# Second bias of experts 0 to 5: weighed and added by GpSimd instead of by products of TensorE

## The chip, the cores and the metric

One core of a Trainium2 chip runs the kernel: one program, one launch. The metric is the device time of an execution in microseconds (us). Engines are named as in the profile: PE is TensorE (its weight loads are PEld), DVE VectorE, ACT ScalarE, POOL GpSimd, SP SyncE. All arrays are fp32 in HBM.

## The reference

x has 3125 rows of 256 features. A graph layer with 50,000 edges comes first, with its residual. Then an expert layer with 8 experts and a capacity of 489 rows each:

```python
x = x + gnn(layernorm(x), edges, ...)
h = layernorm(x)
probs = softmax(h @ gate_w + gate_b);  idx = argmax(probs);  prb = max(probs)
buf[e] = the first 489 rows of h with idx == e
hmid = relu(buf @ w1 + b1[:, None])            # 256 -> 1024
ybuf = hmid @ w2 + b2[:, None]                 # 1024 -> 256
y = ybuf[idx, pos] * prb * kept                # 0 where a row found no place
x = x + nan_to_num(y)
```

The second bias b2 (8 x 256) is added to every row of an expert's result before the row is weighed by its probability.

## The kernel before

The work is tiled by hand; each engine has its own list of instructions, in the order of the code, and semaphores join them. The graph layer takes the first 260 us or so. Then rows are normalized again, their expert is chosen, and GpSimd scatters them into a table in HBM, `dispatched_rows` (L593). The last part goes expert by expert, 492 places for each, as 4 groups of 123 rows (`SP4`).

Products are split to keep fp32's precision: a matrix a is a_hi (rounded) plus a_lo (the rest), and a product is hi x hi + hi x lo + lo x hi. So weights come as w_hi (ScalarE, L732) and w_lo (VectorE, L1475: raw minus w_hi), and the hidden layer as hid_hi (ScalarE, L801) and hid_lo (VectorE, L1544).

PE's list for expert e (L1144 on): `hidden(e)` makes the hidden layer in 8 pieces f of 128, 6 products each (L1115 to L1117), into two banks in turn, so piece f waits until ScalarE has taken piece f-2. `turn_rows(e + 1)` transposes the next expert's rows (L1098). `bias_row` (L1122) opens the result: 4 products of a 40-row selector with b2x, one for each group of rows, which write b2[e] into all 123 rows. Then `add_hidden` (L1129 to L1131) adds 8 pieces x 4 groups x 3 products. The last expert goes group by group.

ScalarE's list in the round of e: for each piece f, hid (L796: relu and first bias) and hid_hi; hid of piece f waits for hid_lo of piece f-2, whose place it takes. Then the next expert's buf_hi and first half of w_hi, then `take_result` of expert e-1 (L804): 4 copies from PE's bank to yb, each scaled by prb, the rows' probabilities. Then the second half of w_hi.

VectorE's list in the round of e: hid_lo of the 8 pieces; after the fourth, w_lo of expert e's second half; after the fifth, prb of expert e-1 (`probabilities`, L1562 and L1563); after the eighth, buf_lo and w_lo of expert e+1's first half; then `finish(e - 1)`: six instructions over all 4 groups (L1572 to L1582) that replace infinities, and add the residual from `tail`; the last of them raises y_ready. In the last round VectorE takes the results of expert 6 itself, in pieces between its hid_lo, and finishes expert 7 group by group.

GpSimd's list: behind the dispatch only the scatters of the finished rows, 4 for each expert (L604), after y_ready. SyncE's list: for each expert, wait for y_ready, load tail (L450), the rows R (L445), and the next raw weights (L440) in two halves, each when the one before has been split.

So in the round of e PE works on expert e, while ScalarE, VectorE and GpSimd bring home expert e-1.

Of the kernel before, what the change touches and what calls it, by code (L numbers as in the profile page):

```python
# [6 lines left out]
ALU = mybir.AluOpType  # L7
# [28 lines left out]
def gnn_then_moe(nc, x, src, dst, conv_w, conv_b, self_w, self_b, gamma, beta,  # L36
                 gate_w, gate_b, w1, b1, w2, b2, out):
    N, D = x.shape
    E = src.shape[0]
    NX, _, F = w1.shape  # L40
# [6 lines left out]
    SP4 = ceil(CAP / 4)  # L47
# [9 lines left out]
    NU = len(PAIRS)  # L57
    GROUP_PAIRS = ((0, 1), (1, 3), (3, 5), (5, 7), (7, 9), (9, 11), (11, 13))
    ROUTES = tuple((PAIRS[a][0], PAIRS[z - 1][1]) for a, z in GROUP_PAIRS)
    BY_POOL = NT - 2  # L60

    TX = NT // XG
# [13 lines left out]
    NSPLIT, SSPLIT = 112, 112  # L76
# [27 lines left out]
    with ExitStack() as ctx:  # L104
# [3 lines left out]
        def sem(name):  # L108
            return ctx.enter_context(nc.semaphore(name))
# [32 lines left out]
        p = Part("a", "a")  # L142
        A = [p.place(f"A{b}", [NP, NT, NP], F32R) for b in range(2)]
        p = Part("oh", "oh")
# [9 lines left out]
        p = Part("y", "y")  # L154
# [21 lines left out]
        p = Part("a", "a")  # L176
# [5 lines left out]
        p = Part("f", "f")  # L182
        h = p.place("h", [NP, HB, D])
        hT_hi = p.place("hT_hi", [128, 2, KD, NP], F32R)
        hT_lo = p.place("hT_lo", [128, 2, KD, NP], F32R)
        p = Part("f", "f")
        dev = p.place("dev", [NP, 2, 2, D])
        acc = p.place("acc", [NP, 2, D])

        p = Part("a", "oh")  # L190
        fx_i = p.place("fx_i", [NP, 2, NCH], I32)
# [9 lines left out]
        p = Part("a", "oh")  # L201
        hid_hi = p.place("hid_hi", [128, KF, SC], F32R)
# [10 lines left out]
        prb = p.place("prb", [SP4, 2, 4])  # L213
        p = Part("y", "y")
# [9 lines left out]
        p = Part("z", "z")  # L224
        R = p.place("R", [SP4, 2, 4, D])
        tail = p.place("tail", [SP4, 2, 4, ROW - D])
        yb = p.place("yb", [SP4, 2, 4, D])
        p = Part("z", "z")
# [6 lines left out]
        def w2_of(a):  # L235
# [102 lines left out]
            sem(s) for s in ("r_turned", "buf_hi_ready", "buf_lo_ready", "hid_done", "hid_relu", "hid_hi_ready",  # L338
                             "hid_lo_ready"))
        exped, probs_ready = sem("exped"), sem("probs_ready")  # L340
        ffn_done, y_copied, y_ready, finish_step = (
            sem(s) for s in ("ffn_done", "y_copied", "y_ready", "finish_step"))
        b2_zeroed, b2_hi_ready, b2_ready = sem("b2_zeroed"), sem("b2_hi_ready"), sem("b2_ready")
# [25 lines left out]
        def split(count, at):  # L369

            return ((0, at), (at, count))
# [27 lines left out]
        @block.sync  # L399
        def _(sp):  # L400
            for c, (v, ready) in enumerate(((dst, dst_ld), (src, src_ld))):
                sp.dma_start(edges[:, c], v.rearrange("(p n) -> p n", p=GRP)).then_inc(ready, 16)
            xt = x.rearrange("(t p) d -> p t d", p=NP)

            def load_x(g):
                for a, z in split(NP, NSPLIT):
                    sp.dma_start(X[a:z, g * TX:(g + 1) * TX, :], xt[a:z, g * TX:(g + 1) * TX, :]).then_inc(x_ld[g], 16)
            for g in range(2):
                load_x(g)
            sp.wait_ge(key_ready, 1)  # L410
            sp.dma_start(keys.rearrange("(p n) -> p n", p=GRP), key[:]).then_inc(keys_stored, 16)
            for g in range(2, XG):
                load_x(g)
            for c, v in enumerate((conv_b, self_b)):
                sp.dma_start(rows[:, c], v.rearrange("(a d) -> a d", a=1).to_broadcast([NP, D])).then_inc(rows_ld, 16)
            sp.dma_start(wg[:], gate_w.rearrange("(k p) e -> p k e", p=128)).then_inc(gate_ld, 16)
            sp.dma_start(b1r[0:NX * KF], b1.rearrange("e (f p) -> (e f) p", p=128)).then_inc(b1_ld, 16)
            for c, v in enumerate((gamma, beta)):
                at = NX * KF + KD * c
                sp.dma_start(b1r[at:at + KD], v.rearrange("(k p) -> k p", p=128)).then_inc(b1_ld, 16)  # L420
            sp.wait_ge(b2_zeroed, 1)
            for a in (0, LO_AT):
                sp.dma_start(b2raw[a:a + NX, 0:D], b2).then_inc(b2_ld, 16)
                sp.dma_start(b2raw[a:a + 1, D:], gate_b.rearrange("(a e) -> a e", a=1)).then_inc(b2_ld, 16)

            sp.wait_ge(consts, NCONST)
            sp.wait_ge(y_hi_ready, NT)
            for e in range(NX):
                rows_of = slots[e * SLOTS:e * SLOTS + SC, :].rearrange("(p j) c -> p j c", j=4)
                for a, z in split(SP4, SSPLIT):  # L430
                    sp.dma_start(rows_of[a:z], empty[a:z].to_broadcast([z - a, 4, ROW])).then_inc(empties_stored, 16)

            def weights(e, first=False):
                sources = (w1[one(e)].rearrange("a (k p) f -> p (a k) f", p=128),
                           w2[one(e)].rearrange("a (k p) d -> p (a k) d", p=128))
                for half, (place, source) in enumerate(zip((w1_of(raw), w2_of(raw)), sources)):
                    if not first:
                        sp.wait_ge(w_hi_ready, 2 * e - 1 + half)
                        sp.wait_ge(w_lo_ready, 2 * e - 1 + half)
                    sp.dma_start(place, source).then_inc(raw_ld[half], 16)  # L440

            def load_rows(e, b):
                rows_of = slots[bass.ds(e * SLOTS, SC), 0:D].rearrange("(p j) c -> p j c", j=4)
                for a, z in split(SP4, SSPLIT):
                    sp.dma_start(R[a:z, b], rows_of[a:z]).then_inc(r_ld[b], 16)  # L445

            def load_tail(e, b):
                rows_of = slots[bass.ds(e * SLOTS, SC), D:ROW].rearrange("(p j) c -> p j c", j=4)
                for a, z in split(SP4, SSPLIT):
                    sp.dma_start(tail[a:z, b], rows_of[a:z]).then_inc(tail_ld[b], 16)  # L450

            sp.wait_ge(sums_done, 1)
            weights(0, True)

            ot = out.rearrange("(t p) d -> p t d", p=NP)
            for (a_pair, z_pair), (t0, t1) in zip(GROUP_PAIRS, ROUTES):
                sp.wait_ge(x2_ready, z_pair)
                for a, z in split(NP, NSPLIT):
                    sp.dma_start(ot[a:z, t0:t1, :], X[a:z, t0:t1, :]).then_inc(out_init, 16)
            sp.wait_ge(scattered, 16 * NT)  # L460
            for b in range(2):
                load_rows(b, b)
            weights(1)
            for b in range(2):
                load_tail(b, b)
            sp.wait_ge(out_init, 32 * len(ROUTES))
            for e in range(2, NX):
                sp.wait_ge(r_turned, KD * (e - 1))
                load_rows(e, e % 2)
                weights(e)  # L470
                sp.wait_ge(y_ready, 4 * (e - 1))
                load_tail(e, e % 2)

            for b in range(2):
                sp.wait_ge(placed[b], 16 * 4 * (NX // 2))
# [3 lines left out]
        def _(pool):  # L479
# [118 lines left out]

            pool.wait_ge(out_init, 32 * len(ROUTES))

            for e in range(NX):
                for j in range(4):
                    pool.wait_ge(y_ready, 4 * e + j + 1)
                    pool.indirect_dma_start(  # L604
                        out=out, out_offset=bass.IndirectOffsetOnAxis(ap=tok_i[:, e % 2, j:j + 1], axis=0),
                        in_=yb[:, e % 2, j, :], in_offset=None,
                        bounds_check=N - 1, oob_is_err=False).then_inc(placed[e % 2], 16)
# [230 lines left out]
        def _(pe):  # L838
# [282 lines left out]
            def bias_row(e, j):  # L1121
                pe.matmul(result(e, j), pick_b2[:, e:e + 1].to_broadcast([LO_AT + NX, SP4]), b2x[:, 0:D],  # L1122
                          start=(e == NX - 1 or j % 2 == 0), stop=False, skip_group_check=True)

            def add_hidden(e, j, f):
                cols = slice(j * SP4, (j + 1) * SP4)
                h, l = w2_of(w_hi[e % 2]), w2_of(w_lo[e % 2])
                o = result(e, j)
                pe.matmul(o, hid_hi[:, f, cols], h[:, f], start=False, stop=False, skip_group_check=True)  # L1129
                pe.matmul(o, hid_hi[:, f, cols], l[:, f], start=False, stop=False, skip_group_check=True)  # L1130
                return pe.matmul(o, hid_lo[:, f, cols], h[:, f], start=False, stop=(f == KF - 1), skip_group_check=True)  # L1131

# [9 lines left out]
            for e in range(NX - 1):  # L1142
                hidden(e)
                turn_rows(e + 1)  # L1144
                results_ready(e)
                for j in range(4):
                    bias_row(e, j)
                for f in range(KF):
                    pe.wait_ge(hid_lo_ready, KF * e + f + 1)
                    for j in range(4):  # L1150
                        mm = add_hidden(e, j, f)
                mm.then_inc(ffn_done, 4)
# [12 lines left out]
        def _(dve):  # L1165
# [417 lines left out]
                                  tail[:, e % 2, j0:j1, RES - D:ROW - D], ALU.add).then_inc(y_ready, j1 - j0)  # L1583

            def finish(e, j0, j1):
                dve.wait_ge(y_copied, 4 * e + j1)
                beyond(e, j0, j1)
                finite(e, j0, j1)
# [61 lines left out]
```

## Time and profile before

| | us |
|---|---|
| median of 3 runs | 548.32 (546.52 to 548.79) |
| the profiled execution, its own time | 549.7 |
| span of its instructions | 547.9 |
| PE busy in the span | 488.1 (89%) |
| VectorE busy | 400.3 (73%) |
| ScalarE busy | 303.5 (55%) |
| GpSimd busy | 220.4 (40%) |
| mean granted TensorE clock | 0.956 |

The profile is one execution, recorded instruction by instruction. A row of the order in time gives the start, the duration, the engine, the line of the kernel, and what was written from what; in brackets the engine's idle time before it and the engine that ended this. A duration includes time in which a started instruction was held up. Ends of PE's products are modelled and overlap the next start: how long one really takes of PE is read from start to start. Times on GpSimd are rough.

### The profile page before, as it was taken

The numbers are of one execution on the slowest core, as the hardware profiler recorded it, in microseconds if no ns is written. First come the engines' busy times: TensorE is split into PE (matmuls) and PEld (weight loads), VectorE is DVE, ScalarE is ACT, GpSimd is POOL, SyncE is SP. The second block draws the span as 40 slices with busy tenths as digits, with TensorE's granted clock in tenths as the row PEclk, the third lists the DMA queues.
The fourth block names the chain that finished last, engine by engine and source line by source line (L and its number), as shares of the span: only waits on it lengthen the run. The fifth ranks groups of instructions, "written<-read, shape, count | busy, mean of one in ns | idle before, by whom it ended". The sixth has DMA issues, their size and how long they took to land.

```text
span 547.9 us, 8416 instructions
## 1 busy us (share of the span) xinstructions
PE 488.1 (89%) x3123; PEld 411.9 (75%) x3123; DVE 400.3 (73%) x688; ACT 303.5 (55%) x588; POOL 220.4 (40%) x164
## 2 busy tenths in 40 slices
PE   2898988999999999999899706999999999999982
PEld 2666766888888888888687504889898989989772
DVE  6698689999888888862588631618786777878884
ACT  3566674454554455453477701938567595856610
POOL 4888118584444444334037750000414052140634
PEclk9999889999999999999899857999999999999977
DMA  8600029600000000000447866622447183553200
GB/s 220 143 2 1 0 87 317 203 1 1 0 1 1 1 0 2 1 0 1 174 121 167 202 147 203 148 78 77 119 138 204 51 262 75 179 154 115 77 18 15
DMA packets 43297, 50.75 MB, mean 93 GB/s; under 512 B 11433, under 2 KB 34968, under 8 KB 43256
## 3 DMA queue, kind: packets, MB, share of 16 engines
q1 hardware_dynamic: 30536, 40.60, 25.7%
q0 software_dynamic: 12144, 9.08, 7.3%
q10 hardware_dynamic: 576, 0.52, 0.4%
q8 instruction: 25, 0.41, 0.3%
q14 instruction: 16, 0.13, 0.1%
HBM read 29.79 MB, written 22.23 MB: 95 GB/s over the span
## 4 chain that ended last, share of the span: by engine, by line
PE 65%; DVE 11%; ACT 3%; issue 3%; DMA 2%; POOL 1%; POOLq 0%; DVEq 0%; ACTq 0%
PE PS L947 25%; PE PS L901 6%; PE PS L1129 5%; PE PS L1131 5%; PE PS L1130 5%; PE PS L1115 5%; PE PS L1117 5%; PE PS L1116 5%; DMA dispatched_rows<-XY,slot_i 2%; PE PS L1098 1%; ACT rT L746 1%; PE PS L981 1%; ACT XY L758 1%; POOL dispatched_rows L593 1%; DVE OHR L1299 1%
## 5 line engine op out<-in xcount | busy, mean ns | idle before, releaser
L947 PE MATMUL PS<-YS,A 125*125 125x512 f32 x625 | 160.4, 404 | 3.3 <-DVE XY L1341 1.9
L670 ACT ACTIVATE A<-PS 125x500 fp32r<-125x500 f32 (+1 forms) x175 | 90.3, 597 | 83.3 <-PE PS L901 83.2
L947 PEld LDWEIGHTS PS<-YS,A 125*125 125x125 f32 x625 | 112.1, 187 | 28.9 <-ACT A L670 3.8
L604 POOL DMA_INDIRECT out<-yb,tok_i x32 | 52.1, 1627 | 167.5 <-issue 90.8
L1544 DVE TENSOR_TENSOR hid_lo<-hid,hid_hi 128x492 fp32r<-128x492 f32 x64 | 42.6, 667 | 47.9 <-ACT hid_hi L801 47.8
L1129 PE MATMUL PS<-w_hi,hid_hi 128*123 128x256 f32 x256 | 74.5, 291 | 2.0 <-DVE hid_lo L1544 2.0
L796 ACT ACTIVATE hid<-PS,b1c 128x492 f32<-128x492 f32 x64 | 42.8, 670 | 57.0 <-PE PS L1117 48.1
L1131 PE MATMUL PS<-w_hi,hid_lo 128*123 128x256 f32 x256 | 73.1, 285 | 0.0
L1130 PE MATMUL PS<-w_lo,hid_hi 128*123 128x256 f32 x256 | 73.0, 285 | 0.0
L1299 DVE TENSOR_TENSOR OHV<-vT,lane_v 128x3150 bf16<-128x3150 bf16 x25 | 67.9, 2715 | 0.0
L556 POOL TENSOR_TENSOR acc<-acc,dev 125x512 f32<-125x512 f32 x23 | 32.0, 1392 | 78.2 <-ACT dev L707 78.1
L1299 DVE TENSOR_TENSOR OHR<-rT,lane_r 128x3150 bf16<-128x3150 bf16 x25 | 47.6, 1906 | 15.8 <-PE PS L901 15.7
L901 PEld LDWEIGHTS PS<-OHV,OHR 128*125 128x125 bf16 x625 | 46.5, 139 | 10.6 <-DVE OHV L1299 1.8
L551 POOL TENSOR_TENSOR A<-A,ident 125x125 fp32r<-125x125 f32 x25 | 43.9, 1757 | 19.7 <-ACT A L670 19.7
L1115 PE MATMUL PS<-buf_hi,w_hi 128*128 128x492 f32 x128 | 49.5, 387 | 2.5 <-ACT hid L796 1.4
L1129 PEld LDWEIGHTS PS<-w_hi,hid_hi 128*123 128x123 f32 x256 | 48.2, 188 | 3.9 <-DVE hid_lo L1544 2.4
L1116 PE MATMUL PS<-buf_lo,w_hi 128*128 128x492 f32 x128 | 49.4, 386 | 0.0
L1117 PE MATMUL PS<-buf_hi,w_lo 128*128 128x492 f32 x128 | 49.3, 385 | 0.0
L901 PE MATMUL PS<-OHV,OHR 128*125 128x125 bf16 x625 | 47.4, 222 | 1.4 <-DVE OHV L1299 1.4
L1130 PEld LDWEIGHTS PS<-w_lo,hid_hi 128*123 128x123 f32 x256 | 48.4, 189 | 0.0
L1131 PEld LDWEIGHTS PS<-w_hi,hid_lo 128*123 128x123 f32 x256 | 48.3, 189 | 0.0
L593 POOL DMA_INDIRECT dispatched_rows<-XY,slot_i x25 | 31.8, 1273 | 32.4 <-ACT XY L758 18.7
(208 smaller groups left out, 845.7 us busy)
## 6 DMA issues: line engine op xcount, KB each, us to landing
raw<-in_L_ffn_w SPq DMA_DIRECT2D x16, 1024.0 KB, 7.1
dispatched_rows<-empty SPq DMA_DIRECT2D x8, 917.0 KB
tail<-dispatched_rows SPq DMA_DIRECT2D x8, 469.0 KB
R<-dispatched_rows SPq DMA_DIRECT2D x8, 448.0 KB
XY<-in_x SPq DMA_DIRECT2D x5, 560.0 KB
out<-XY SPq DMA_DIRECT2D x5, 448.0 KB
dispatched_rows<-empty SPq DMA_DIRECT2D x8, 90.1 KB
out<-yb,tok_i POOLq DMA_INDIRECT x32, 6.4
```

The costliest lines, as they stand in the source:

```text
L551: pool.tensor_tensor(own, own.bitcast(F32), ident[0:NP, 0:NP], ALU.add).then_inc(own_added, 1)
L604: pool.indirect_dma_start(out=out, out_offset=bass.IndirectOffsetOnAxis(ap=tok_i[:, e % 2, j:j + 1], axis=0), in_=yb[:, e % 2, j, :], in_o ...
L670: act.activation(A[(t + 1) % 2][:, :, c[0] * CN:(c[0] + n) * CN].rearrange("p q (c w) -> p c q w", w=CN), PS[0:NP, count_bank(t, s), 0:n * ...
L901: mm = pe.matmul(PS[0:NP, count_bank(t, s), i * NP:(i + 1) * NP], OHR[t % 2][:, c, 0:NP], OHV[t % 2][:, c, 0:NP], start=True, stop=True)
L947: mm = pe.matmul(o, A[(t + 1) % 2][:, q, :], YS[:, q].rearrange("p c d -> p (c d)"), start=(i == 0), stop=(i == NT - 1))
L1115: pe.matmul(PS[:, 2 + f % 2, 0:SC], h[:, k, cols], buf_hi[:, k], start=(k == 0), stop=False)
L1116: pe.matmul(PS[:, 2 + f % 2, 0:SC], h[:, k, cols], buf_lo[:, k], start=False, stop=False)
L1117: mm = pe.matmul(PS[:, 2 + f % 2, 0:SC], l[:, k, cols], buf_hi[:, k], start=False, stop=(k == KD - 1))
L1129: pe.matmul(o, hid_hi[:, f, cols], h[:, f], start=False, stop=False, skip_group_check=True)
L1130: pe.matmul(o, hid_hi[:, f, cols], l[:, f], start=False, stop=False, skip_group_check=True)
L1131: return pe.matmul(o, hid_lo[:, f, cols], h[:, f], start=False, stop=(f == KF - 1), skip_group_check=True)
L1299: return dve.tensor_tensor(oh[t % 2][:].rearrange("e c (l u) -> e c l u", u=2), numbers[:, t * CPT:(t + 1) * CPT, :].unsqueeze(2).to_broad ...
```

## The change

The bias of experts 0 to 5 (`BIAS_BY_POOL = NX - 2`) is no longer written by PE. SyncE loads the six bias rows once, the same for all 123 partitions (b2_rows), behind the first weights. In the round in which ScalarE takes the results of expert e, GpSimd first multiplies the bias row by the probability of each row (four tensor_scalar into b2_part, one for each group), when prb is ready; then it adds each group to yb, when ScalarE's copy of that group is done. VectorE's finish waits for the adds (y_biased). PE's first hidden product now opens the bank. Experts 6 and 7 stay as they were.

```diff
+    BIAS_BY_POOL = NX - 2
...
+        p = Part("f", "f")
+        b2_rows = p.place("b2_rows", [SP4, BIAS_BY_POOL, D])
+        b2_part = p.place("b2_part", [SP4, 4, D])
...
             sp.wait_ge(sums_done, 1)
             weights(0, True)
+            for a, z in split(SP4, SSPLIT):
+                sp.dma_start(b2_rows[a:z], b2[0:BIAS_BY_POOL].unsqueeze(0).to_broadcast([z - a, BIAS_BY_POOL, D])
+                             ).then_inc(b2_rows_ld, 16)
...
+            def add_b2(e):
+                pool.wait_ge(b2_rows_ld, 32)
+                pool.wait_ge(probs_ready, e + 1)
+                for j in range(4):
+                    pool.tensor_scalar(b2_part[:, j], b2_rows[:, e], prb[:, e % 2, j:j + 1], None,
+                                       ALU.mult).then_inc(b2_weighed, 1)
+                for j in range(4):
+                    pool.wait_ge(b2_weighed, 4 * e + j + 1)
+                    pool.wait_ge(y_copied, 4 * e + j + 1)
+                    pool.tensor_tensor(yb[:, e % 2, j], yb[:, e % 2, j], b2_part[:, j], ALU.add).then_inc(y_biased, 1)
+
             for e in range(NX):
+                if e < BIAS_BY_POOL:
+                    add_b2(e)
                 for j in range(4):
                     pool.wait_ge(y_ready, 4 * e + j + 1)
...
+            def opens(e, j, f):
+
+                return e < BIAS_BY_POOL and j % 2 == 0 and f == 0
+
             def add_hidden(e, j, f):
...
-                pe.matmul(o, hid_hi[:, f, cols], h[:, f], start=False, stop=False, skip_group_check=True)
+                pe.matmul(o, hid_hi[:, f, cols], h[:, f], start=opens(e, j, f), stop=False, skip_group_check=True)
...
                 for j in range(4):
-                    bias_row(e, j)
+                    if e >= BIAS_BY_POOL:
+                        bias_row(e, j)
...
             def finish(e, j0, j1):
+                if e < BIAS_BY_POOL:
+                    dve.wait_ge(y_biased, 4 * e + j1)
                 dve.wait_ge(y_copied, 4 * e + j1)
```

PE's list between two experts, before (the transposes of the next rows, the four bias products, the first products of the result):

```order
L1098 MATMUL PS<-ident,R 128x123 x7
L1122 MATMUL PS<-b2x,pick_b 123x256 [waits w_lo_ready,w_hi_ready]
L1122 MATMUL PS<-b2x,pick_b 123x256 x3
L1129 MATMUL PS<-w_hi_108,hid_hi 123x256 [waits hid_lo_ready]
L1130 MATMUL PS<-w_lo_109,hid_hi 123x256
```

and now (line numbers are those of the changed kernel):

```order
L1119 MATMUL PS<-ident,R 128x123 x7
L1154 MATMUL PS<-w_hi_110,hid_hi 123x256 [waits hid_lo_ready,w_lo_ready,w_hi_ready]
L1155 MATMUL PS<-w_lo_111,hid_hi 123x256
L1156 MATMUL PS<-w_hi_110,hid_lo 123x256
```

The four bias products are gone, and the first product of the result has taken over their waits for the weights.

GpSimd's list behind the dispatch, which held only scatters, is now, for the first two experts (b_rows is b2_rows, b_part is b2_part):

```order
L613 TENSOR_SCALAR b_part<-b_rows,prb 123x256 [waits probs_ready,b2_rows_ld,out_init]
L613 TENSOR_SCALAR b_part<-b_rows,prb 123x256 x3
L618 TENSOR_TENSOR yb<-yb,b_part 123x256 [waits y_copied,b2_weighed] x4
L625 DMA out<-yb,tok_i 3125x256 [waits y_ready] x4
L613 TENSOR_SCALAR b_part<-b_rows,prb 123x256 [waits probs_ready,b2_rows_ld]
L613 TENSOR_SCALAR b_part<-b_rows,prb 123x256 x3
L618 TENSOR_TENSOR yb<-yb,b_part 123x256 [waits y_copied,b2_weighed] x4
```

The scatters of one expert stand ahead of the weighing for the next.

VectorE's list at the start of finish is now:

```order
L1501 TENSOR_TENSOR w_lo_111<-raw,w_hi_110 128x2048 [waits w_hi_ready]
L1584 CAST tok_i<-tail 123x4 [waits tail_ld0]
L1598 TENSOR_SCALAR fin_a<-yb 123x1024 [waits y_copied,y_biased,finish_step]
L1599 SCALAR_TENSOR_TENSOR fin_b<-yb,fin_a 123x1024 [waits finish_step]
```

Its order is as it was; fin_a has the wait for y_biased in addition.

## Rows read from the trace of the kernel before

**Rows 1.** Stages: us, then busy us (and instructions) of PE, PEld, DVE, ACT, POOL, clock, DMA.
```profile
409.00:433.00 24.00, 24.00 (x161) 21.95 (x160) 17.66 (x22) 16.23 (x25) 6.12 (x4) 1.00 0.50 144
```
**Rows 2.** Order in time, PE, around the bias of one expert (start us, duration us).
```profile
423.36 0.72 PE L1122 MATMUL PS<-b2x,pick_b 40*123 40x256 f32 x4
424.01 0.38 PE L1129 MATMUL PS<-w_hi,hid_hi 128*123 128x256 f32 x1
```
**Rows 3.** Order in time, VectorE, the same round.
```profile
422.21 0.18 DVE L1563 RECIPROCAL prb<-sum 123x4 f32<-123x4 f32 x1
...
427.48 2.29 DVE L1475 TENSOR_TENSOR w_lo<-raw,w_hi 128x2048 fp32r<-128x2048 f32 x1 [0.92 <-ACT w_hi L732]
...
429.88 0.69 DVE L1572 TENSOR_SCALAR fin_a<-yb 123x1024 f32<-123x1024 f32 x1
...
435.29 1.23 DVE L1582 TENSOR_TENSOR yb<-fin_b,tail 123x1024 f32<-123x1024 f32 x1
438.34 0.67 DVE L1544 TENSOR_TENSOR hid_lo<-hid,hid_hi 128x492 fp32r<-128x492 f32 x1 [1.83 <-ACT hid_hi L801]
```
**Rows 4.** Order in time, ScalarE: copies of results, and first and third hid of the next round.
```profile
427.33 1.57 ACT L804 ACTIVATE yb<-PS,prb 123x256 f32<-123x256 f32 x4
...
436.99 0.67 ACT L796 ACTIVATE hid<-PS,b1c 128x492 f32<-128x492 f32 x1 [6.29 <-PE PS L1117]
...
439.67 0.66 ACT L796 ACTIVATE hid<-PS,b1c 128x492 f32<-128x492 f32 x1
```
**Rows 5.** Order in time, PE: start of the third hidden piece of that round.
```profile
438.13 0.38 PE L1115 MATMUL PS<-buf_hi,w_hi 128*128 128x492 f32 x1
```
**Rows 6.** Order in time, GpSimd: scatters of results.
```profile
390.06 1.41 POOL L604 DMA_INDIRECT out<-yb,tok_i  x1 [66.24 <-issue]
...
441.93 1.41 POOL L604 DMA_INDIRECT out<-yb,tok_i  x1 [0.31 <-issue]
443.64 2.86 POOL L604 DMA_INDIRECT out<-yb,tok_i  x1 [0.30 <-issue]
```
**Rows 7.** Order in time, VectorE: end of the first finish, and the w_lo beside a scatter.
```profile
387.80 1.23 DVE L1582 TENSOR_TENSOR yb<-fin_b,tail 123x1024 f32<-123x1024 f32 x1
...
442.93 2.29 DVE L1475 TENSOR_TENSOR w_lo<-raw,w_hi 128x2048 fp32r<-128x2048 f32 x1
```
**Rows 8.** Stages, columns as in rows 1: the last expert, from its first hid_lo.
```profile
509.54:541.00 31.46, 25.27 (x136) 21.30 (x134) 28.49 (x67) 10.81 (x19) 16.36 (x11) 0.89 0.18 43
```
**Rows 9.** Order in time, VectorE: first hid_lo of the last expert.
```profile
509.54 0.67 DVE L1544 TENSOR_TENSOR hid_lo<-hid,hid_hi 128x492 fp32r<-128x492 f32 x1 [1.81 <-ACT hid_hi L801]
```
**Rows 10.** DMA issues: KB each, median us to landing.
```profile
raw<-in_L_ffn_w SPq DMA_DIRECT2D x16, 1024.0 KB, 7.1
```
**Rows 11.** Stages, columns as in rows 1: the 15 us behind the first weights.
```profile
275.00:290.00 15.00, 14.18 (x113) 11.85 (x113) 12.39 (x60) 11.70 (x28) 7.02 (x6) 1.00 0.49 127
```
**Rows 12.** GpSimd's lines: duration ns min/median/max, first and last start, shapes.
```profile
L526 POOL TENSOR_SCALAR h<-XY,mv,rstd x20: 1210/1234/3202, 22.6 to 59.7; 125x256 f32<-125x256 f32 x20
...
L551 POOL TENSOR_TENSOR A<-A,ident x25: 404/1965/4136, 73.0 to 254.3; 125x125 fp32r<-125x125 f32 x25
...
L556 POOL TENSOR_TENSOR acc<-acc,dev x23: 1286/1294/2475, 114.2 to 258.3; 125x512 f32<-125x512 f32 x23
...
L493 POOL TENSOR_SCALAR_AFFINE_SELECT ident<-ident x1: 294/294/294, 2.9 to 2.9; 128x128 f32<-128x128 f32 x1
```
**Rows 13.** Order in time, GpSimd: two instructions beside VectorE's work.
```profile
27.45 1.82 POOL L526 TENSOR_SCALAR h<-XY,mv,rstd 125x256 f32<-125x256 f32 x1
...
110.56 3.00 POOL L545 TENSOR_TENSOR Z<-Z,bias 125x1280 f32<-125x1280 f32 x1
```
**Rows 14.** Order in time, VectorE: the instructions beside them, and one dev alone.
```profile
27.37 0.82 DVE L1245 TENSOR_TENSOR ku<-kg,pack_base 125x640 f32<-125x640 f32 x1
...
111.58 2.26 DVE L1348 TENSOR_TENSOR dev<-XY,shift 125x256 f32<-125x256 f32 x1
...
119.65 0.41 DVE L1348 TENSOR_TENSOR dev<-XY,shift 125x256 f32<-125x256 f32 x1
```

More of the change, by code:

```diff
@@ L340, in gnn_then_moe @@
         exped, probs_ready = sem("exped"), sem("probs_ready")
+        b2_rows_ld, b2_weighed, y_biased = sem("b2_rows_ld"), sem("b2_weighed"), sem("y_biased")
         ffn_done, y_copied, y_ready, finish_step = (
```

## The prediction

> **What bounds the kernel now.** I read the table of stages first, to find which engine is never idle where the change is made. In a round of the expert part (one expert's products, some 24 us) PE is busy 24.00 of 24.00 us at a granted clock of 1.00 [rows 1]; VectorE is busy 17.66, ScalarE 16.23 and GpSimd 6.12. So PE sets the pace, and each microsecond taken from PE is a microsecond of the round as long as nobody makes PE wait. PE's order in time shows what the bias costs: its four products begin at 423.36 and the first product of the hidden layer behind them at 424.01 [rows 2], so 0.65 us a round. (The 0.72 in the row is the modelled end, which overlaps the next product.)
>
> Next come the spare times of the engines that the change puts work before. VectorE's order [rows 3]: prb of the expert before is ready at 422.39; w_lo runs from 427.48 to 429.77; then "finish" goes from fin_a at 429.88 to the end of yb at 436.52, 6.64 us; then the next hid_lo starts at 438.34 after 1.83 us of waiting for ScalarE. That 1.83 is the first spare. The hid_lo ends at 439.01, and the ScalarE instruction that needs its place, the third hid, starts at 439.67 [rows 4]: 0.66 more. PE's third group of the round starts at 438.13 [rows 5] and needs the first hid, done at 436.99 + 0.67 = 437.66 [rows 4]: 0.47 more. So finish may end 1.83 + 0.66 + 0.47 = 2.96 us later before PE stops; since PE comes 0.65 earlier after the change, 2.31 remain.
>
> GpSimd's order [rows 6]: after finish come four scatters of result rows, 1.71 us apart, 1.41 us each. The first starts 1.03 us after the end of finish (387.80 + 1.23 = 389.03 [rows 7], then 390.06). One of them took 2.86 instead of 1.41: it began at 443.64, inside VectorE's w_lo of 442.93 to 445.22 [rows 7], and ends 1.41 after that. Until the next results GpSimd idles.
>
> Last, the end: from the first hid_lo of the last expert at 509.54 (1.81 us waited [rows 9]) VectorE is busy 28.49 of 31.46 us, PE 25.27 [rows 8]. So from there on VectorE carries the end, and a shift of that hid_lo shifts the end of the kernel.
>
> **What goes.** PE loses 4 bias products in each of 6 rounds: 6 x 0.65 = 3.9 us. The flag that opens a bank moves to the first hidden product; this adds no instruction.
>
> **What comes once.** SyncE loads 6 bias rows for 123 partitions, 123 x 6 KB = 0.76 MB, behind the first weights and ahead of the output rows. A load of 1.02 MB lands in 7.1 us [rows 10], so this one takes about 5. It delays the rows of X in the queue, but the DMA engines are only half busy for the 15 us behind it (0.49 [rows 11]), and nothing waits for those rows before the dispatch ends. Cost taken as 0; 5 us at most if the queue had no gap.
>
> **What comes in each of six rounds.** GpSimd weighs the bias: 4 tensor_scalar of 123x256, when prb is there and the scatters of the expert before are through. Then it adds it: 4 tensor_tensor of 123x256, each after ScalarE's copy of that quarter. VectorE's finish now waits for the last add; behind it in VectorE's order stand the next eight hid_lo, for which ScalarE and PE wait, and behind the end of finish the scatters and SyncE's next loads.
>
> *An add.* GpSimd's tensor_tensor takes 0.404 us at 125 elements and 1.286 at 512 at its shortest [rows 12]: 2.28 ns for each further element, so 0.404 + 131 x 2.28 ns = 0.70 us at 256, and 2.8 us for four.
>
> *A weighing*, s. The nearest row is tensor_scalar at 125x256: 1.21 us at its shortest, but with two operations and two scalars from memory; the new one has one of each. That is the upper bound. The lower is twice the one-input affine_select of 128 elements, 2 x 0.294 = 0.59 [rows 12]. I take the middle, 0.90, and keep both ends. The Trainium skill, "GPSIMD Engine Reference", section 4.1, speaks of one-input operations at roughly line rate; from its clock of 1.2 GHz my estimate would be 0.21 us plus a start, say 0.3. By that the sum below would end at 548.0 instead of 556.6; the 1.21 us of the nearest row speaks against it.
>
> *The lock.* GpSimd and VectorE hold each other up in this trace. A GpSimd tensor_scalar began at 27.45 and took 1.82 instead of 1.21 [rows 13], since VectorE's tensor_tensor with two inputs in SBUF ran from 27.37 to 28.19 [rows 14]. The other way round, VectorE's dev, which takes 0.41, took 2.26 from 111.58 [rows 14], until GpSimd's add of 110.56 to 113.56 was done [rows 13]. hid_lo and w_lo are such two-input instructions too. The first copied quarter is there at about 427.8 [rows 4], when w_lo has held the memory since 427.48 [rows 3]. So the adds start when w_lo ends, at 429.8, just when finish would have started: finish is late by four adds, 2.8 us, even if the weighing costs nothing.
>
> **The sum.** Being late makes the scatters late, these the next weighing, and so on: a ring through VectorE and GpSimd, which PE can't shorten. One turn, from the end of one finish to the end of the next: 1.03 to the first scatter, 4 scatters 3 x 1.71 + 1.41 + 0.30 = 6.84, the wait of one scatter for w_lo 2.86 - 1.41 = 1.45, four weighings 4s, one hid_lo in their way 0.67, w_lo in the way of the weighings or adds 2.29, four adds 2.8, finish 6.64. Together 21.7 + 4s, with s = 0.90 25.3 us, against 23.1 for PE alone (23.74 before, less 0.65). The ring is longer and sets the round. Finishes 0 to 5 span five turns: before, 389.03 to 507.73 (509.54 - 1.81), 118.7 us; after, 5 x 25.3 = 126.6, so +7.9. The first finish comes 2.8 late less one round's 0.65: +2.15. At the last expert 1.81 us of spare go off [rows 9]. 7.9 + 2.15 - 1.81 = +8.3 us. PE's 3.9 us are all lost in waiting. On the profiled execution's 549.7 us that gives 558.0; the median of the runs is 548.3, 1.4 below it, so the forecast is **556.6 us**. With s = 0.59 the ring is 24.1 and the time 550.4; with s = 1.21 it is 26.6 and 562.8.
>
> **The rivals.**
>
> *No lock, PE's gain comes through (faster).* If GpSimd's adds run beside w_lo, the last ends about 0.7 after the last copy (427.33 + 1.57 [rows 4]), by 430.6 at the latest, 0.7 after finish's old start and inside the 2.31 of spare. The ring without its three waits is 17.3 + 3.6 = 20.9, under 23.1. Then all 3.9 us count: 544.4. The point from which it decides: finish begins less than 2.3 us after the end of w_lo. Against it stand rows 13 and 14 and the scatter of 2.86 us. Chance 0.11.
>
> *Short weighing (no change).* With s at 0.6 or less the ring comes to 24.1 or less; with s = 0.3 to 22.9, under PE's round. Then finish is just 2.8 late, 0.5 over the spare, the round is 23.1 + 0.5 = 23.6, and 5 x (23.6 - 23.74) + 2.15 - 1.81 = -0.3: 548.0. So 548 to 550.4. For it: one operation instead of two. Chance 0.17.
>
> *Weighing as dear as the row with two operations, and late loads.* s = 1.21 gives 562.8. There SyncE's weight load, queued behind the wait for finish, comes late as well: it then takes 7.1 us to land [rows 10] and w_hi, w_lo and the adds follow. 563 and more. Chance 0.12.
>
> **How the numbers follow.** The main case (s from 0.65 to 1.2, 551 to 562) has 0.60. A measurement of this kernel tells about 0.5% from no change, 2.7 us: slower is 0.60 + 0.12 = 0.72, same 0.17, faster 0.11. The range, 546.5 to 563.0, leaves out most of the fast rival and most of the dear one, some 0.2 together.
>
> **What would show it.** Right: in the changed profile the bias products of PE number 8 instead of 32; finish waits for GpSimd's adds, with the adds starting as w_lo ends; PE has gaps in the middle of the hidden layer's first products, released by ScalarE's hid; rounds of 24 to 26.6 us for experts 2 to 6; and GpSimd busy nearly without a break from scatter to add. Wrong: rounds of 23.1 us with PE busy throughout (no lock), weighings well under 0.6 us, or VectorE still idle before the first hid_lo of a round. A dispatch that ends later than before would say that the bias load was not hidden.

## The result, and the profile after

The changed kernel takes 553.45 us (median of 4 runs, 550.74 to 555.88), the kernel before 548.56 in the same comparison (one of its four runs, of 556.52, was in a slower state, and the ratios here leave such runs out): 1.0096 of it, 95% interval 1.005 to 1.0141. A second measurement beside the later experiments gave 1.0112 (1.0051 to 1.0172). So the change makes the kernel slower, by 5 to 6 us. The forecast was 556.6, 8.3 us slower.

The medians carry a scatter that the change doesn't explain: the expert part began at 339.2 us in the profiled execution before, at 333.1 in the one after, at 336.8 in a second one of the unaltered changed kernel, and between 334.7 and 342.6 in the experiments. PE waits there for the dispatch's DMAs (17.9 us before), which end sooner or later; why was not looked into. So below each run also has the length of its expert part, from PE's first product of it to the end of the span: 547.9 - 339.2 = 208.7 us before, 548.9 - 333.1 = 215.8 after, 7.1 more.

First, in the profile after, the stage that answers to [rows 1], and the one behind it (us, then busy us of PE, PEld, DVE, ACT, POOL, clock, DMA):

```profile
409.00:433.00 24.00, 22.81 (x151) 20.50 (x150) 17.50 (x22) 15.61 (x25) 15.36 (x12) 1.00 0.51 144
433.00:457.00 24.00, 21.63 (x146) 19.56 (x145) 16.98 (x21) 15.87 (x25) 14.68 (x12) 1.00 0.53 152
```

PE, which was never idle there, now is, 1.2 and 2.4 us in 24. GpSimd is busy 15 us instead of 6. The granted clock is still 1.00.

One round of VectorE, which answers to [rows 3]:

```profile
423.68 2.29 DVE L1501 TENSOR_TENSOR w_lo<-raw,w_hi 128x2048 fp32r<-128x2048 f32 x1 [1.82 <-ACT w_hi L753]
425.89 0.70 DVE L1584 CAST tok_i<-tail 123x4 int32<-123x4 f32 x1
428.73 0.69 DVE L1598 TENSOR_SCALAR fin_a<-yb 123x1024 f32<-123x1024 f32 x1 [2.14 <-issue]
...
434.15 1.22 DVE L1608 TENSOR_TENSOR yb<-fin_b,tail 123x1024 f32<-123x1024 f32 x1
435.29 1.24 DVE L1570 TENSOR_TENSOR hid_lo<-hid,hid_hi 128x492 fp32r<-128x492 f32 x2
```

Finish starts 2.76 us after the end of w_lo (423.68 + 2.29 = 425.97), where before it started 0.11 behind it. (The bracket of fin_a names no engine; the last add ends at 428.64, 0.09 ahead of it, see below.) And hid_lo follows finish without a gap: the 1.83 us of spare are used up. GpSimd in the same round, from its scatters on, which answers to [rows 6]:

```profile
415.07 2.88 POOL L625 DMA_INDIRECT out<-yb,tok_i  x1 [0.30 <-issue]
418.26 1.40 POOL L625 DMA_INDIRECT out<-yb,tok_i  x1 [0.30 <-issue]
419.69 3.63 POOL L613 TENSOR_SCALAR b_part<-b_rows,prb 123x256 f32<-123x256 f32 x4
424.15 4.49 POOL L618 TENSOR_TENSOR yb<-yb,b_part 123x256 f32<-123x256 f32 x4 [0.83 <-ACT yb L825]
```

The four adds take 4.49 us, from 424.15 to 428.64: the first began inside w_lo (423.68 to 425.97) and was held until about its end, since four adds alone take 2.9. But look at the bracket: ahead of the adds GpSimd had been idle for 0.83 us, waiting for ScalarE's copies. The weighing was done in time. The two groups answer to [rows 12] (duration in ns, min/median/max):

```profile
L613 POOL TENSOR_SCALAR b_part<-b_rows,prb x24: 913/916/1244, 368.2 to 497.8; 123x256 f32<-123x256 f32 x24
...
L618 POOL TENSOR_TENSOR yb<-yb,b_part x24: 721/739/2429, 373.6 to 503.6; 123x256 f32<-123x256 f32 x24
```

What was late, then? SyncE's list of the round and ScalarE's:

```profile
410.59 1.46 SPq L455 DMA_DIRECT2D tail<-dispatched_rows  x2
412.10 1.43 SPq L450 DMA_DIRECT2D R<-dispatched_rows  x2
413.63 3.49 SPq L445 DMA_DIRECT2D raw<-in_L_ffn_w  x2
```

```profile
421.73 1.92 ACT L753 ACTIVATE w_hi<-raw 128x2048 fp32r<-128x2048 f32 x1 [0.92 <-DMA raw<-in_L_ffn_w]
423.56 1.54 ACT L825 ACTIVATE yb<-PS,prb 123x256 f32<-123x256 f32 x4
```

The finish before ended at 410.57, and only then does SyncE load the tail, the rows and the weights. ScalarE has to wait for these weights. The waits of the expert part say the same (us in total, times, longest):

```profile
PE PS L1119 <- DMA R<-dispatched_rows: 8.3, 5, 2.2
POOL yb L618 <- ACT yb L825: 7.1, 6, 1.8
ACT w_hi L753 <- DMA raw<-in_L_ffn_w: 6.8, 8, 1.2
...
PE PS L1136 <- ACT hid L817: 2.3, 5, 0.8
```

Before the change PE waited for the rows once, 0.4 us (the weight load of L1098), for ScalarE's hid 1.4 us in 3 waits, and ScalarE never waited for weights. So PE's new waits are nearly all for rows. The ring of this round, added up from these lines: finish's end to the issue of the weights 413.63 - 410.57 = 3.06; to the start of w_hi 8.10; to that of w_lo 1.95; w_lo 2.29; to the start of finish 2.76; finish 6.64; together 24.80, and the next finish ends at 435.37, 24.80 later. GpSimd's scatters and weighing don't occur in it.

### The profile page after: what moved, and what is told of

Read it like the earlier page. It is cut to its first block, busy times and chain, and to the rows that moved or that the text cites. A ratio compares the mean times of both kernels' runs of the same rounds, so it can differ in the third digit from the quotient of the medians.

```text
span 548.9 us, 8451 instructions
## 1 busy us (share of the span) xinstructions
PE 485.8 (89%) x3099; PEld 407.9 (74%) x3099; DVE 404.6 (74%) x688; ACT 303.6 (55%) x588; POOL 272.4 (50%) x212
## 4 chain that ended last, share of the span: by engine, by line
PE 40%; DVE 19%; issue 9%; DMA 8%; ACT 6%; SPq 3%; POOL 1%; POOLq 0%; DVEq 0%; ACTq 0%
PE PS L968 25%; DMA raw<-in_L_ffn_w 8%; PE PS L922 6%; DVE fin_b L1607 2%; DVE fin_b L1599 2%; DVE yb L1608 2%; DVE fin_a L1605 2%; ACT yb L825 2%; DVE fin_b L1600 1%; PE PS L1002 1%; SPq L455 1%; SPq L450 1%; DVE fin_a L1598 1%; DVE hid_lo L1570 1%; ACT rT L767 1%
## 5 line engine op out<-in xcount | busy, mean ns | idle before, releaser
L625 POOL DMA_INDIRECT out<-yb,tok_i x32 | 54.5, 1702 | 64.8 <-DVE yb L1608 50.6
L564 POOL TENSOR_TENSOR acc<-acc,dev 125x512 f32<-125x512 f32 x23 | 35.4, 1537 | 77.8 <-ACT dev L728 77.7
L1570 DVE TENSOR_TENSOR hid_lo<-hid,hid_hi 128x492 fp32r<-128x492 f32 x64 | 44.0, 696 | 31.5 <-ACT hid_hi L822 31.4
L1325 DVE TENSOR_TENSOR OHV<-vT,lane_v 128x3150 bf16<-128x3150 bf16 x25 | 65.6, 2625 | 0.0
L559 POOL TENSOR_TENSOR A<-A,ident 125x125 fp32r<-125x125 f32 x25 | 40.9, 1635 | 19.6 <-ACT A L691 19.6
```

The lines of the kernel that those rows point to most:

```text
L625: pool.indirect_dma_start(out=out, out_offset=bass.IndirectOffsetOnAxis(ap=tok_i[:, e % 2, j:j + 1], axis=0), in_=yb[:, e % 2, j, :], in_o ...
L1325: return dve.tensor_tensor(oh[t % 2][:].rearrange("e c (l u) -> e c l u", u=2), numbers[:, t * CPT:(t + 1) * CPT, :].unsqueeze(2).to_broad ...
L1570: dve.tensor_tensor(hid_lo[:, f], hid[:, f % 2], hid_hi[:, f].bitcast(F32), ALU.subtract).then_inc(hid_lo_ready, 1)
```

## The experiments

All but the first comparison were timed in five rounds against the kernel before on the same chip. "Turns" is the time from the end of the first finish over all four groups to that of the sixth (five turns), "expert part" as above, each from the run's one profiled execution.

| run | ratio to before (95%) | turns, us | one turn | expert part, us |
|---|---|---|---|---|
| before | 1 | 118.71 | 23.7 | 208.7 |
| changed | 1.0096 (1.0050 to 1.0141) | 126.22 | 25.2 | 215.8 |
| changed, again | 1.0112 (1.0051 to 1.0172) | 126.52 | 25.3 | 216.2 |
| bias left out | 0.9912 (0.9880 to 0.9944) | 115.03 | 23.0 | 204.6 |
| no weighing | 1.0182 (1.0128 to 1.0235) | 128.24 | 25.6 | 217.9 |
| loads ahead | 0.9974 (0.9939 to 1.0009) | 119.34 | 23.9 | 209.0 |
| VectorE adds | 1.0050 (1.0018 to 1.0083) | 120.88 | 24.2 | 210.2 |
| VectorE adds, loads ahead | 0.9910 (0.9874 to 0.9947) | 114.35 | 22.9 | 203.6 |
| adds ahead, no weighing | 0.9851 (0.9805 to 0.9898) | 114.39 | 22.9 | 203.4 |
| before, loads ahead | 0.9995 (0.9958 to 1.0033) | 118.53 | 23.7 | 208.6 |
| before, with the load | 1.0012 (0.9976 to 1.0049) | 118.55 | 23.7 | 208.7 |
| adds ahead | 1.0016 (0.9978 to 1.0054) | 121.64 | 24.3 | 210.8 |
| adds before scatters | 1.0055 (1.0015 to 1.0094) | 116.46 | 23.3 | 211.6 |

**The two theories.** A: w_lo holds off the adds, finish is late, and SyncE's order hands this on through the loads. B, the forecast's: the ring goes from finish through GpSimd's scatters and weighing to the adds.

**Bias left out** (the change without load, weighing, adds and wait).

```diff
-            for a, z in split(SP4, SSPLIT):
-                sp.dma_start(b2_rows[a:z], b2[0:BIAS_BY_POOL]...
...
-                if e < BIAS_BY_POOL:
-                    add_b2(e)
...
-                if e < BIAS_BY_POOL:
-                    dve.wait_ge(y_biased, 4 * e + j1)
```

> Leaves out the second bias of experts 0 to 5 altogether: no products of PE, no load of b2, no work of GpSimd, no wait of finish. It measures the gain alone. Both theories: PE 0.65 us shorter in 6 rounds, rounds of 23.1 us, 3.9 us under the kernel before (ratio 0.993). If PE's bias products were hidden by something, ratio 1.000.

Expert part 4.1 us shorter, 0.74 a turn; ratio 0.9912. PE's gain is real and as large as forecast; the change buys it with more than it is worth.

**No weighing.**

```diff
-                pool.wait_ge(probs_ready, e + 1)
-                for j in range(4):
-                    pool.tensor_scalar(b2_part[:, j], b2_rows[:, e], prb[:, e % 2, j:j + 1], None,
-                                       ALU.mult).then_inc(b2_weighed, 1)
                 for j in range(4):
-                    pool.wait_ge(b2_weighed, 4 * e + j + 1)
                     pool.wait_ge(y_copied, 4 * e + j + 1)
-                    pool.tensor_tensor(yb[:, e % 2, j], yb[:, e % 2, j], b2_part[:, j], ALU.add).then_inc(y_biased, 1)
+                    pool.tensor_tensor(yb[:, e % 2, j], yb[:, e % 2, j], b2_rows[:, e], ALU.add).then_inc(y_biased, 1)
```

> Leaves out the weighing: GpSimd adds b2's rows to yb without multiplying them by prb. Theory A (the ring runs through SyncE: finish late, so the loads of rows and weights behind its wait are late, so w_hi, w_lo, the adds and the next finish are late; GpSimd's weighing has spare time): nothing changes against the changed kernel, about 5 us over the kernel before, finish still 25 us apart. Theory B (the forecast's ring: finish, scatters, weighing, adds, finish): four weighings of 0.92 us less in the ring, 25.3 - 3.7 = 21.6 us, so PE sets the round again and the time is within 1 us of the kernel before.

B falls: 3.7 us less work of GpSimd in a turn, and the turn is no shorter. GpSimd just waits longer for ScalarE's copies, and the adds take as long (order in time, GpSimd):

```profile
452.57 4.50 POOL L613 TENSOR_TENSOR yb<-yb,b_rows 123x256 f32<-123x256 f32 x4 [5.50 <-ACT yb L820]
```

It is even 0.3 to 0.4 us a turn longer than the changed kernel, and the ratio, 1.0182, lies above A's 1.009 (its interval starts at 1.0128), so A gave the direction and not the size. Why was not settled; PE waits for rows here as well (7.3 us in 4 waits), and the weights landed in 8.7 us at the median against 8.4.

**Loads ahead.** SyncE's wait for y_ready, with the tail behind it, goes behind the next expert's rows and weights.

```diff
-            for e in range(2, NX):
-                sp.wait_ge(r_turned, KD * (e - 1))
-                load_rows(e, e % 2)
-                weights(e)
-                sp.wait_ge(y_ready, 4 * (e - 1))
-                load_tail(e, e % 2)
+            for e in range(2, NX + 1):
+                if e < NX:
+                    sp.wait_ge(r_turned, KD * (e - 1))
+                    load_rows(e, e % 2)
+                    weights(e)
+                if e > 2:
+                    sp.wait_ge(y_ready, 4 * (e - 2))
+                    load_tail(e - 1, (e - 1) % 2)
```

> The changed kernel with SyncE's loads in another order: the wait for y_ready and the load of tail come behind the next expert's rows and weights, so that these no longer stand behind finish. Theory A: no more waits of PE for rows and of ScalarE for raw weights; finish still starts 2.8 us late because w_lo holds off the adds, which costs PE 0.9 us a round; finish 24.0 us apart, about 2 us over the kernel before (ratio 1.003), 3 to 5 us under the changed kernel. Theory B: nothing changes, 5 us over the kernel before (ratio 1.009), finish 25 us apart.

The turn falls from 25.2 to 23.9 us, A's number; the waits for rows are gone from the list, and of those for weights 0.5 us in one wait is left. The ratio, 0.9974 (up to 1.0009), is better than the 1.003 expected. The lock is still there (GpSimd, then VectorE, in order of time): the adds meet w_lo, and finish starts 2.76 us after w_lo's end at 451.19:

```profile
445.86 3.63 POOL L615 TENSOR_SCALAR b_part<-b_rows,prb 123x256 f32<-123x256 f32 x4
449.46 4.40 POOL L620 TENSOR_TENSOR yb<-yb,b_part 123x256 f32<-123x256 f32 x4
```

```profile
448.82 2.37 DVE L1503 TENSOR_TENSOR w_lo<-raw,w_hi 128x2048 fp32r<-128x2048 f32 x1 [0.79 <-ACT w_hi L755]
451.11 0.70 DVE L1586 CAST tok_i<-tail 123x4 int32<-123x4 f32 x1
453.95 0.70 DVE L1600 TENSOR_SCALAR fin_a<-yb 123x1024 f32<-123x1024 f32 x1 [2.14 <-issue]
```

Against the bias left out (23.0) this costs 0.9 a turn, and PE now waits for ScalarE's hid (4.8 us in 8 waits) and no longer for rows: finish is late by more than the spare. By the forecast's 2.31 us of spare it would be 2.76 - 2.31 = 0.45, so the spare came out some 0.4 us too large.

One thing is new here: in five of the six rounds GpSimd no longer waits for the copies, and the adds follow the weighing without a gap. So the forecast's ring is closed in this run, at 23.9 us and not 25.3: from the end of finish at 436.73 to the weighing 9.1, weighing 3.6, adds 4.5, finish 6.6. That it doesn't set the pace is read from the rows and not from a run of its own: w_lo began 0.67 us before the weighing ended (448.82 against 449.49) and ran to 451.19, so a shorter weighing would have met it as well.

**VectorE adds** (no work of GpSimd, SyncE's order as in the changed kernel).

```diff
-                if e < BIAS_BY_POOL:
-                    dve.wait_ge(y_biased, 4 * e + j1)
                 dve.wait_ge(y_copied, 4 * e + j1)
+                if e < BIAS_BY_POOL:
+                    dve.wait_ge(b2_rows_ld, 32)
+                    for j in range(j0, j1):
+                        ins = dve.scalar_tensor_tensor(out=yb[:, e % 2, j], in0=b2_rows[:, e],
+                                                       scalar=prb[:, e % 2, j:j + 1], in1=yb[:, e % 2, j],
+                                                       op0=ALU.mult, op1=ALU.add)
+                    then(ins)
```

> Same output as the changed kernel, but VectorE weighs and adds the bias itself at the head of finish, in four scalar_tensor_tensor of 123x256 (0.43 us each by the row of that form), and GpSimd does none of it; SyncE's order as in the changed kernel. If the lock and GpSimd's pace are the cost: finish ends 1.7 us late, inside the 2.3 us of spare, PE stays busy, 3.9 us under the kernel before (ratio 0.993). If any lateness of finish goes straight into the loads and the rounds: 5 x 1.0 us more, about the time of the kernel before (ratio 1.000 to 1.002).

A miss: I expected PE's gain in full, since 1.7 us lay inside the spare, and 1.0050 is more than the second theory's 1.002 as well. The bias does cost VectorE just 1.68 us, and no lock is left, but PE waits for rows and ScalarE for weights nearly as in the changed kernel (waits, then VectorE's order in time):

```profile
PE PS L1117 <- DMA R<-dispatched_rows: 5.7, 5, 2.0
ACT w_hi L751 <- DMA raw<-in_L_ffn_w: 5.6, 7, 1.2
```

```profile
448.77 2.29 DVE L1499 TENSOR_TENSOR w_lo<-raw,w_hi 128x2048 fp32r<-128x2048 f32 x1 [2.19 <-ACT w_hi L751]
450.98 0.16 DVE L1582 CAST tok_i<-tail 123x4 int32<-123x4 f32 x1
451.18 1.68 DVE L1614 SCALAR_TENSOR_TENSOR yb<-b_rows,prb,yb 123x256 f32<-123x256 f32 x4
```

So the spare of the loads behind finish is smaller than that of hid_lo, and 1.7 us use it up. The trace before held this spare, at the transposes of the next rows (SyncE, then PE):

```profile
414.15 1.43 SPq L445 DMA_DIRECT2D R<-dispatched_rows  x2
422.43 1.00 PE L1098 MATMUL PS<-ident,R 123*128 123x123 f32 x8
```

PE needed the rows 8.3 us after their issue here, and 7.7 to 8.3 in the five rounds from 390 us on. In the changed kernel PE waited for them each time and began 6.6 to 7.7 us after the issue, 7.1 at the median. That leaves an estimated 1.0 us, and 0.4 once PE comes 0.65 earlier.

**VectorE adds, loads ahead**: both of the last two edits together; it computes what the changed kernel computes.

> Same output as the changed kernel; VectorE weighs and adds the bias (four scalar_tensor_tensor at the head of finish, 1.7 us), and SyncE loads rows and weights ahead of its wait for y_ready. Theory A (lock makes finish late, SyncE's order hands that on to PE): both causes are gone, finishes 23.1 us apart, PE busy throughout, 3.9 us under the kernel before (ratio 0.993). If the vector's own 1.7 us were enough to hold up PE through hid_lo (spare 2.3 us mis-read): about 0 (ratio 1.000).

As A had it: turns of 22.9 us, ratio 0.9910. This version beats both kernels: 544.1 us against 548.9 before, on the same chip.

**Adds ahead, no weighing** (loads ahead, no weighing as above, and in ScalarE's list the copies ahead of w_hi).

```diff
                 if e + 1 < NX:
                     high_rows(e + 1)
-                    high_part(e + 1, 0)
                 if 1 <= e < NX - 1:
...
                         take_result(e - 1, j)
                 if e + 1 < NX:
+                    high_part(e + 1, 0)
                     high_part(e + 1, 1)
```

> Leaves out the weighing (GpSimd adds b2's rows unscaled), loads ahead as before, and ScalarE takes the results before it makes w_hi of the next expert, not after, so that GpSimd's four adds fall into the time in which VectorE waits for w_hi and does not hold the memory. If the lock with w_lo is what makes finish late: the adds take 2.9 us instead of 4.5, w_lo starts 1.5 us later than before and finish 1.5 to 1.7, inside the spare; finishes 23.1 us apart, 3.9 us under the kernel before (ratio 0.993). If GpSimd's adds are late for another reason: finishes 23.9 us apart as with the loads ahead alone, ratio 0.998.

The same four adds, now between buf_lo and w_lo (GpSimd, VectorE):

```profile
443.39 2.83 POOL L615 TENSOR_TENSOR yb<-yb,b_rows 123x256 f32<-123x256 f32 x4 [1.67 <-ACT yb L822]
```

```profile
446.17 2.29 DVE L1498 TENSOR_TENSOR w_lo<-raw,w_hi 128x2048 fp32r<-128x2048 f32 x1 [2.37 <-ACT w_hi L750]
448.38 0.16 DVE L1581 CAST tok_i<-tail 123x4 int32<-123x4 f32 x1
448.58 0.69 DVE L1595 TENSOR_SCALAR fin_a<-yb 123x1024 f32<-123x1024 f32 x1
```

2.83 us instead of 4.50 with the same instructions: the lock with w_lo is the difference, and finish follows w_lo at once again. Turns 22.9, as with the bias left out. Against the loads ahead two things differ, the place of the copies and the weighing; that the place moves the adds out of w_lo is read from these rows. (The ratio of 0.9851 is more than the 5.3 us of the expert part explain; in the profiled executions the other 3.0 us lie in the stages ahead, where nothing was changed.)

**Before, loads ahead**, and **before, with the load**: two controls.

> The kernel before with SyncE's loads ahead and nothing else. Theory A: finish was early enough there, PE set the round, so nothing changes (ratio 1.000, finishes 23.7 us apart). If the order of the loads is a gain by itself, whatever finish does: 2 to 4 us under the kernel before.

> The kernel before with the load of six bias rows for 123 partitions added where the change puts it (VectorE waits for it once, before the first finish), and nothing else of the change. Both theories: hidden, ratio 1.000, expert part unchanged. If the load delays the output rows and with them the dispatch: up to 5 us more, ratio 1.009.

Turns of 23.7 and expert parts of 208.6 and 208.7 in both. The order of the loads costs nothing as long as finish is early, and the bias load is hidden. **Changed, again** (in the table above):

> The changed kernel once more, unaltered, for a narrower interval and beside the others on one chip. Both theories: 4 to 6 us over the kernel before (ratio 1.007 to 1.011), the six finishes 25.2 us apart.

**Adds ahead**: the run with the copies ahead, but with the weighing.

> As the run with the adds ahead, but with the weighing: same output as the changed kernel. GpSimd scatters (7 us), then weighs (3.7 us), then adds; the weighing ends some 1.5 us after ScalarE's copies, so the adds meet w_lo again. Theory: here, for the first time, GpSimd's own pace counts, finishes 24.0 to 24.6 us apart, ratio 0.999 to 1.005. If only the lock and the loads ever counted: as without the weighing, finishes 22.9 us apart, ratio 0.985 to 0.993.

Turns of 24.3, ratio 1.0016, as forecast: here GpSimd's pace does count. The weighing ends after the copies, and the adds meet w_lo halfway, which in turn takes 3.47 us:

```profile
447.02 3.64 POOL L615 TENSOR_SCALAR b_part<-b_rows,prb 123x256 f32<-123x256 f32 x4
450.63 4.87 POOL L620 TENSOR_TENSOR yb<-yb,b_part 123x256 f32<-123x256 f32 x4
```

```profile
451.44 3.47 DVE L1503 TENSOR_TENSOR w_lo<-raw,w_hi 128x2048 fp32r<-128x2048 f32 x1 [2.25 <-ACT w_hi L755]
```

**Adds before scatters**: that run, with GpSimd's list turned round.

```diff
             for e in range(NX):
                 if e < BIAS_BY_POOL:
                     add_b2(e)
-                for j in range(4):
-                    pool.wait_ge(y_ready, 4 * e + j + 1)
...
+                if e >= 1:
+                    scatter(e - 1)
+            scatter(NX - 1)
```

> Same output as the changed kernel, all of the bias on GpSimd: loads ahead, results taken before w_hi, and GpSimd weighs and adds expert e before it scatters expert e-1, so that the weighing starts with prb and is done before the copies. If GpSimd's pace was what was left: finishes 22.9 to 23.1 us apart, PE busy, 3.9 us under the kernel before (ratio 0.993 or lower). If the late scatters then meet finish in memory or hold up yb: 23.5 us and more, ratio 0.998.

Half a miss. The turn falls to 23.3 us, so GpSimd's order was most of what was left; but the ratio is 1.0055 instead of 0.993, and the end, behind the sixth finish, is 6 us longer (44.0 us instead of 37.9), since the tokens of expert 6 need the places of expert 4, whose scatters now stand behind the adds of expert 5:

```profile
DVE tok_i L1591 <- DMA out<-yb,tok_i: 6.2, 1, 6.2
```

## Why the prediction was right, and where not

**The direction and most of the size.** The sum spoke of the expert part: +8.3 us. Measured there: +7.1 and +7.5. Its terms: five turns 126.6, measured 126.2 and 126.5; the first finish 2.15 later, measured 1.8 (from PE's first product, 49.9 before, 51.7 after); at the last expert 1.81 of spare gone, measured 2.3 (from the end of the sixth finish to the end, 40.2 before, 37.9 after). The median rose by less, 4.9 us; the interval of its ratio, 2.7 to 7.7 us, holds 7.1, and by the scatter ahead of the expert part no more can be said.

**The gain.** 3.9 us by PE's products; 4.1 with the bias left out. PE loses it all in waiting, as said, but not where it was said: of the signs named, the gaps released by ScalarE's hid did not come (2.3 us in 5 waits, 1.4 in 3 before), and PE waits 8.3 us for rows instead. The other signs came true.

**The price of an add and of a weighing.** 0.70 and 0.90 us were forecast, 0.72 and 0.91 measured at the shortest. The Trainium skill's "roughly line-rate" for one input ("GPSIMD Engine Reference", section 4.1) does not hold for this tensor_scalar: my estimate of 0.3 us from it is a third of what the row shows.

**The lock.** Forecast: the adds start when w_lo ends, and finish is 2.8 us late. Measured 2.76; the adds ahead show that it is the meeting with w_lo, and not the adds themselves. Rival one (no lock) is out.

**The load of b2.** Taken as 0; the control agrees. (Two slips bear on no term: the load it was compared with is 1024 KB, 1.05 MB and not 1.02, and the scatter of 2.86 us ended 1.28 us after w_lo, not 1.41.)

**The step that failed** is the ring: "Being late makes the scatters late, these the next weighing, and so on". In the changed kernel GpSimd was never the late one; it waited for the copies in each round, and without the weighing the turn was no shorter. The ring closes through SyncE, whose list puts the wait for finish ahead of the next rows and weights. I had seen this order, and gave it to the dear rival only, as "late loads" on top. That both rings come to 25 us (21.7 + 4 x 0.90 = 25.3 on paper, 24.80 in the round added up above) is chance: with the loads ahead, where GpSimd no longer waits for the copies, the forecast's own ring measures 23.9, since no hid_lo stood in the weighings' way (0.67) and w_lo held the adds for 1.6 us (4.40 - 2.8) and not for 2.29. The loads' spare, which I never worked out, is smaller than hid_lo's 2.31 us: VectorE's 1.7 already exceeds it. With the loads ahead, only the late finish is left, 0.9 us a turn; with the lock taken out as well, nothing.

So the 7 us have two causes, and each was taken away without the other: the loads' order is worth 126.2 - 119.3 = 6.9 us of the turns, the lock 126.2 - 120.9 = 5.3, both together 11.9 (126.2 - 114.35), nearly the sum of the two, and as much as the bias left out gives (126.2 - 115.0 = 11.2). (The edit behind the 5.3 also takes the weighing from GpSimd, which by the run without it costs nothing there, and gives VectorE 1.68 us more; no run frees GpSimd's own adds of w_lo with SyncE's order as it was.)

## What to carry to other kernels

Before work moves to an engine that another one holds up in the trace, look at what that other runs at that moment: the same four adds cost 2.8 us in a gap and 4.5 beside one long two-input instruction. When a wait gets later, follow every queue that stands behind the same event, the loads' too; the shortest spare decides, and it need not be on a compute engine. And a queue's wait belongs behind the loads that do not need it: that order cost nothing before, and 7 us as soon as the event came late.

## What the runs showed of the hardware

A cast of 123x4 elements on VectorE took 0.70 us beside GpSimd's adds and 0.16 without them: even a tiny instruction was held up. So was a scatter's start on GpSimd: the one at 415.07 began inside VectorE's w_lo of 414.39 to 416.68 and took 2.88 us, the next 1.40. And weight loads of 1024 KB landed in 7.1 us at the median before, in 8.4 in the changed kernel; with the loads ahead it was 6.1 in the kernel before and 6.3 in the changed one. The queue's order goes with the difference; what makes it was not tested.
